# Two reductions moved within the step, gathers spread seven to a step, and TensorE waiting for gathered rows directly

**Profiler page.** One profiled execution on the slowest core, in us unless ns is written; L12 is line 12 of the kernel. 1 busy time (PEld: TensorE's weight loads), 2 busy tenths in 40 slices (PEclk: granted clock), 3 DMA queues, 4 the chain that ended last, 5 costly groups with the idle time before them and its releaser, 6 DMA issues.

```text
span 1024.9 us, 10073 instructions
## 1 busy us (share of the span) xinstructions
PE 923.5 (90%) x3368; PEld 617.4 (60%) x3368; DVE 873.4 (85%) x783; ACT 549.2 (54%) x586; POOL 799.6 (78%) x454
## 2 busy tenths in 40 slices
PE   0014899999999999999999999999999999999998
PEld 0003566666666666666666666666667666666654
DVE  4002898989999998989999999989999999999894
ACT  1002566556656655655566565666555665656542
POOL 6755899998769999998679999998666666676651
PEclk9998899999999999999999999999999999999999
DMA  5024333323222333333222222333322211222000
GB/s 177 13 54 110 79 81 80 80 80 79 62 48 54 76 78 80 80 80 79 75 71 59 53 63 76 80 80 78 75 75 75 65 49 50 67 72 76 1 0 1
DMA packets 43541, 69.47 MB, mean 68 GB/s; under 512 B 9489, under 2 KB 12561, under 8 KB 43234
## 3 DMA queue, kind: packets, MB, share of 16 engines
q1 hardware_dynamic: 37346, 65.67, 24.6%
q0 software_dynamic: 6144, 3.16, 1.9%
HBM read 65.64 MB, written 3.15 MB: 67 GB/s over the span
## 4 chain that ended last, share of the span: by engine, by line
PE 64%; DVE 14%; issue 6%; ACT 3%; POOL 2%; DVEq 0%; ACTq 0%
PE acc L362 21%; PE acc L384 13%; PE acc L373 13%; PE acc L374 12%; DVE prod L519 6%; PE right L342 4%; ACT prod_hi L583 3%; DVE prod_lo L524 3%; DVE pprod L510 2%; DVE sums L483 2%; POOL prod_lo L278 1%; PE right L319 1%; POOL rows L271 0%; PE right L424 0%; DVE h_in L549 0%
## 5 line engine op out<-in xcount | busy, mean ns | idle before, releaser
L278 POOL TENSOR_TENSOR prod_lo<-prod,prod_hi 128x1024 fp32r<-128x1024 f32 x256 | 613.4, 2401 | 160.7 <-ACT prod_hi L583 156.7
L519 DVE TENSOR_TENSOR prod<-right,left 128x1024 f32<-128x1024 f32 x416 | 489.8, 1215 | 49.3 <-PE right L342 39.6
L583 ACT CAST prod_hi<-prod 128x1024 fp32r<-128x1024 f32 x256 | 269.1, 1051 | 251.2 <-DVE prod L519 244.7
L373 PE MATMUL acc<-prod_hi,w_hi 128*128 128x512 f32 x768 | 309.4, 403 | 21.4 <-ACT prod_hi L583 20.3
L384 PE MATMUL acc<-prod_lo,w_hi 128*128 128x512 f32 x768 | 304.7, 478 | 5.3 <-POOL prod_lo L278 5.1
L362 PE MATMUL acc<-prod,w_full 128*128 128x512 f32 x640 | 302.6, 595 | 1.2 <-DVE prod L519 1.2
L374 PE MATMUL acc<-prod_hi,w_lo 128*128 128x512 f32 x768 | 302.5, 394 | 0.0
L271 POOL DMA_INDIRECT rows<-in_tbl,idx x192 | 185.5, 966 | 40.4 <-issue 36.2
L384 PEld LDWEIGHTS acc<-prod_lo,w_hi 128*128 128x128 f32 x768 | 142.7, 189 | 106.7 <-issue 75.1
L373 PEld LDWEIGHTS acc<-prod_hi,w_hi 128*128 128x128 f32 x768 | 144.8, 189 | 79.5 <-ACT prod_hi L583 29.8
L362 PEld LDWEIGHTS acc<-prod,w_full 128*128 128x128 f32 x640 | 121.5, 190 | 92.6 <-issue 77.7
(11 more groups left out here) (47 smaller groups left out, 264.1 us busy)
## 6 DMA issues: line engine op xcount, KB each, us to landing
left<-x_dram SPq DMA_DIRECT2D x192, 256.0 KB
left<-x_dram SPq DMA_DIRECT2D x96, 80.0 KB
rows<-in_tbl,idx POOLq DMA_INDIRECT x192, 2.3
x_dram<-x_full SPq DMA_DIRECT2D x32, 96.0 KB, 1.9
prod<-in_w_split SPq DMA_DIRECT2D x2, 1024.0 KB, 7.0
w_full<-in_w_plain SPq DMA_DIRECT2D x1, 512.0 KB, 9.2
top<-in_W_top SPq DMA_DIRECT2D x1, 512.0 KB, 8.4
sums<-in_picks SPq DMA_DIRECT2D x1, 320.0 KB, 5.7
```

Source lines behind the costliest of these rows:

```text
L278: nc.gpsimd.tensor_tensor(prod_lo[:, n % SPLIT_RING], prod[:, RING_NO[s, j] % RING], prod_hi[:, n % SPLIT_RING].bitcast(F32), ALU.subtract) \
L373: nc.tensor.matmul(acc, w_hi[:, 2 * w + e, :], hi, start=(j in (0, NP0) and e == 0), stop=False)
L519: nc.vector.tensor_tensor(prod[:, n % RING], r, two, ALU.mult).then_inc(multiplied, 1)
L583: nc.scalar.copy(prod_hi[:, n % SPLIT_RING], src).then_inc(hi_ready, 1)
```

**Old kernel.**

- time, three runs: 1027.75, 1028.6 and 5305.78 us
- profiled execution: 1026.69 us, span 1024.9 us
- PE, DVE, ACT, POOL busy, share of the span: 90%, 85%, 54%, 78%
- sums over y, 16 of them, first and last start: 135.6 and 980.6 us
- a reduction over k on DVE: 1.21 us
- a gather on POOL; prod_lo on POOL: 0.97 us; 2.40 us
- the last gather starts: 698.2 us
- granted TensorE clock: 0.99 of full
- PE waits for the first block's rows: 62.8 us

**Task.**

```python
e = stack([tbl_f[ids[:, f]] for f in range(48)], axis=1)        # 512 x 48 x 32
x0 = xk = transpose(e, (0, 2, 1))                               # b, k, f
for i, (W, b) in enumerate(((W0, b0), (W1, b1))):
    cross = einsum('bkf,bkg->bkfg', x0, xk).reshape(512, 32, -1)
    z = relu(einsum('bkc,cd->bkd', cross, W) + b)               # 128 channels
    if i != 1: xk, direct = split(z, 2, axis=2)
    else:      direct = z
    results.append(direct)
z = concatenate(results, axis=2).sum(axis=1)                    # sum over k: 512 x 192
h = concatenate([z, dense_ctx], axis=1)
h = maximum(h @ W_top1 + b_top1, 0); h = maximum(h @ W_top2 + b_top2, 0)
y = h @ W_top3
```

**Change tried.** Three constants, and the way in which TensorE learns of gathered rows. The sum over y moves from behind pair 2 to behind pair 6, that over z from behind pair 6 to behind pair 9. A block's 48 gathers are issued over seven steps, seven in each of six and six in the last, those two by two ahead of its first three prod_lo operations. TensorE waits on the semaphore of the gathers, where GpSimd waited on it and then raised another for TensorE.

```diff
-GATHERS_PER_STEP = 8
+GATHERS_PER_STEP = 7
...
-DVE_SUM0 = 2
-DVE_SUM1 = 6
+DVE_SUM0 = 6
+DVE_SUM1 = 9
...
             for f in range(F):
                 gather(0, f)
-            pool.wait_ge(gathered[0], 16 * F)
-            pool.sem_inc(tile_in, 1)
...
+                last = bool(features) and features[-1] == F - 1
                 for n, j in enumerate(lows):
-                    for f in features[len(features) * n // len(lows):len(features) * (n + 1) // len(lows)]:
+                    for f in features[len(features) * n // len(lows):len(features) * (n + 1) // len(lows)] \
+                            if not last else features[2 * n:2 * n + 2]:
                         gather(m, f)
                     low(s, j)
-                if features and features[-1] == F - 1:
-                    pool.wait_ge(gathered[m], 16 * F)
-                    pool.sem_inc(tile_in, 1)
...
             def transpose(t):
-                pe.wait_ge(tile_in, t // TPB + 1)
+                pe.wait_ge(gathered[t // TPB], 16 * F)
```

More of the change, by code:

```diff
@@ L191, in build @@
         zeroed = sem("zeroed")
-        tile_in = sem("tile_in")
         transposed = sem("transposed")
```

**Effect.** Slower: a run takes 1.4% more time than it did.

| | before | after |
|---|---|---|
| median of four runs | 1028.57 us | 1042.83 us |
| lowest to highest | 1027.75 to 5305.78 us | 1041.88 to 1044.49 us |
| span of the profiled execution | 1024.9 us | 1041.7 us |
| PE, DVE, ACT, POOL busy | 90%, 85%, 54%, 78% | 89%, 84%, 53%, 77% |

The ratio is 1.0141, with a 95% interval of 1.0125 to 1.0157. One execution of before, of 5305.78 us, is not in it. The forecast was 1024 us, 1015 to 1033.

A forecast was written before the change was run, and what follows sets the result against it. TensorE was taken to hold the steps over tiles, its waits being what can be won. The terms, 15 x -0.1 - 18 x 0.1 - 0.1, gave some 3 to 4 us off 1028: 1024 us, 1015 to 1033 in 8 of 10 cases.

The forecast's parts named there:

- The step that failed: Sum over y behind pair 6: about 0.5 of 0.71 us gone at pair 4, new wait at pair 7, plus 0.1 us.
- the 0.58 us at pair 7: TensorE's cost in the odd step, where the sum over z at 341.48 delays the product of pair 7.
- the prediction's own reading of the odd step: VectorE waits 1.91 us, then runs from 336.94 without a pause; the sum over z delays pair 7's product.
- The route to a slower kernel: Sum over y loses its free place, even-step pairs 7 and 8 pay 1.2 us, odd gains nothing: plus 15 us, 1043.
- The sum over z: Moved behind pair 9 in odd steps: 0.58 us goes at pair 7, some 0.4 us returns at pair 10, minus 0.2.
- Seven gathers a step: Leave GpSimd 1 us more room in the 18 steps that gather; estimated gain 0.1 us a step.
- TensorE waiting for the rows itself: Waiting directly for the gathered rows saves 0.1 us once.

**Why the prediction was wrong.**

A step has pairs 0 to 16, each two products that VectorE makes; TensorE lays out their right-hand operand ("right") and contracts them, twelve of the seventeen once ScalarE has rounded them (prod_hi) and GpSimd or VectorE has made the rest (prod_lo). xs is a small VectorE operation behind pair 16 that prepares the input of a later tile.

**The main cause.** The sum over y was moved out of the one stretch of the step in which VectorE's work is free, and into the stretch that sets the step's length. With the sum over y alone moved from behind pair 2 to behind pair 6, the kernel took 1041.52 us against 1027.77: 13.8 us, by ratio 1.0134. The boundary is VectorE's wait for right at pair 4: behind pair 3, just ahead of it, the sum gave 1026.07 us against 1027.86, and behind pair 4, just behind it, 1037.72. In the changed kernel, with both sums put back and the gathers left as changed, the time was 1033.12 instead of 1042.83 us; the rest of the loss is the crowded gathers, below.

**What the loop is.** With the sum over y moved, the steps go round like this. TensorE lays out right for pair 4; VectorE then goes without a pause through pairs 4 to 16, four prod_lo, the two low parts (ys and xs) and pair 0 of the next step; ScalarE rounds pair 0; TensorE starts the step with it and reaches the place where it lays out right for pair 4 again. From VectorE's xs operation to pair 4 that takes 7.08 us. VectorE is done with pairs 0 to 3 some 1.7 us before that and waits; the sum over y put there, behind pair 2 or 3, costs nothing. Put behind pair 4 or pair 6 it adds to the loop, less only what was idle there: with the sum over y behind pair 6 that stretch was 21.84 us, without a sum 20.29, and the loop grew from 27.97 to 28.92 us in steps without gathers, from about 28.3 to 28.9 in most of those with them. No run put the sum over z ahead of the wait, where VectorE idles 1.9 us in odd steps of the kernel before, so whether that gains is open.

**The step that failed.** The prediction said that moving the sum over y to behind pair 6 would cost 0.1 us per two steps, where it cost 0.6 to 0.95: 0.5 us won at pair 4, a wait like the 0.58 us at pair 7 added, "since VectorE then waits 1.6 us at pair 4 instead of 0.36". It had the wait right (1.73 us) and read it the wrong way round, as room that the engine has gained. A wait at that place is time in which VectorE has nothing to do and which it cannot lend to the pairs behind; work taken from ahead of the wait buys nothing, and the 1.2 us come due behind it. The prediction added up TensorE's waits in the pairs that it looked at. There 0.34 us were won at pair 4 and 0.84 and 0.30 us lost at pairs 7 and 8. It left out where the delay goes at the end of the step: TensorE now waits 0.62 us in even and 0.53 us in odd steps for prod_hi of the first pair, where even steps had waited 0.25 to 0.56 us and odd ones not at all. In the last steps, without gathers, two steps went from 56.5 us (28.36 + 28.14) to 57.3 (28.99 + 28.31) by the whole change. What could have told it was in the prediction's own reading of the odd step: VectorE waits 1.91 us, "then runs from 336.94 without a pause".

**The route to a slower kernel** was named: the sum over y loses its free place, pairs 7 and 8 of the even step pay for it, the odd step gains nothing, and the time ends at 1043 us. Its mechanism came true: pairs 7 and 8 wait 0.84 and 0.30 us. That 1043 was met (1042.83) is in part luck. With both sums moved and the gathers as before the kernel took 1039.56 us, 11.8 more than before and not 15, and the changed kernel's other loss is the crowded gathers, which the route did not hold. Its second half was off: moving the sum over z does gain. The route's 1043 us lay outside the range of 1015 to 1033, which should have reached it.

**The sum over z** was put at minus 0.2 us per two steps, 0.58 us gone at pair 7 and 0.4 back at pair 10. Right in sign and nearly in size: 0.44 us stands at pair 10, and with both sums moved the kernel took 1039.56 us, 2.0 us less than with the sum over y alone, 0.13 us per two steps. The traces put the gain down to VectorE more than to TensorE's waits: the sum now stands between the prod_lo of pair 7 and the product of pair 10 that waits for it, and VectorE's stretch from pair 4 to xs is 0.13 us shorter.

**The crowded gathers** were not priced at all. In three steps two gathers ahead of each of three prod_lo operations let these start 4.78 us apart, where with one gather it is 3.52; TensorE waited 2.09 and 1.14 us for them, and steps 6, 14 and 22 grew from 28.1 to 31.1 us. The gathers changed alone made 1033.12 us against 1027.77, 5.4 us more; spread one by one in the same step, with all else as changed, the kernel took 1037.64 instead of 1042.83.

**Seven gathers a step** were put at a gain of 0.1 us a step. Right in size where the sums stay in their places: odd steps with gathers went from 28.4 to 28.1 us with the gathers changed alone, even ones stayed at 28.4. In the changed kernel the gain is gone: with the sums moved, odd steps took 28.4 us with eight gathers and 28.3 with seven, even ones 28.9 and 29.0. Outside the three steps with the crowded gathers VectorE then has no wait left but the one at pair 4, and more room on GpSimd does not shorten its work.

**TensorE waiting for the rows itself** was put at 0.1 us once. It had waited 62.8 us behind GpSimd's queue and waits 62.9 us for the DMA now. No run tried it alone; the traces show no effect of that size either way.

**What to carry to other kernels.**

When two engines wait for each other once a step, find the stretch of each that ends in such a wait: small work belongs there, ahead of the wait. Here sixteen sums of 1.22 us ahead of it cost nothing, and just behind it 9.9 us in all. A longer wait after a change is not won room; ask what work left the stretch ahead of it and which stretch has it now. Spread the side work of an engine that is nearly full evenly over its main work, since two pieces in one gap made a step 31.1 us long, and the same pieces one at a time 29.0.

**What the runs showed of the hardware that was not expected.**

The two reductions have the same duration, and do not cost VectorE the same. In the kernel with the sum over y alone moved:

```profile
773.87 1.21 DVE L519 TENSOR_TENSOR prod<-right,left 128x1024 f32<-128x1024 f32 x1
775.11 1.22 DVE L483 TENSOR_REDUCE sums<-y 64x128 f32<-64x1024 f32 x1
776.36 1.23 DVE L510 TENSOR_TENSOR pprod<-right,left 128x1024 f32<-128x1024 f32 x1
777.62 2.36 DVE L519 TENSOR_TENSOR prod<-right,left 128x1024 f32<-128x1024 f32 x2
```

The starts lie 1.24, 1.25 and 1.26 us apart. Around the sum over z, in the changed kernel:

```profile
349.00 1.21 DVE L520 TENSOR_TENSOR prod_lo<-pprod,prod_hi 128x1024 fp32r<-128x1024 f32 x1
350.13 1.21 DVE L479 TENSOR_REDUCE sums<-z 128x128 f32<-128x1024 f32 x1
351.25 1.22 DVE L506 TENSOR_TENSOR pprod<-right,left 128x1024 f32<-128x1024 f32 x1
352.38 2.34 DVE L515 TENSOR_TENSOR prod<-right,left 128x1024 f32<-128x1024 f32 x2
```

Here they lie 1.13, 1.12 and 1.13 us apart: each operation starts before the one ahead of it has ended. The sum over y works on partitions 64 to 127, and three starts around it come some 0.12 us later each, 0.36 us in all. In the kernel with the sum over y alone moved, the sum over z, on partitions 0 to 127, stands behind the same pair 6 in odd steps, and the starts around it lie 1.13, 1.12 and 1.14 us apart (802.78, 803.91, 805.03 and 806.17 us). With the sum behind pair 4 only two starts are late (the stretch was 21.70 us instead of 21.84): there the next operation reads and writes SBUF, while pair 7 reads SBUF and writes PSUM, and the next write to SBUF, pair 8, is late as well. The Trainium skill, "VectorE: DVE Perf Modes", section "Two Vector instructions with no wait between them", states a model in which an instruction is held until the earlier ones have finished when one of its inputs starts in another group of 32 partitions than the first input of the last instruction that read the same memory, or its output in another than the last output into that memory. By that model two starts are held around pair 4 and three around pair 6, and the trace agrees with both counts. No run here moved the sum to other partitions, so that the partitions are the reason is read from the traces and not shown by an experiment.
